# Row angles from ScalarE, coefficients ahead of column angles, row sines ahead of column sines in the first block of a four-layer model

## The edit

ScalarE makes the row angles `uG` with 16 scaled copies of `ang`, in place of four GpSimd products. GpSimd makes the coefficients directly after `ang16`, then the column angles. VectorE phases the rows right after group 0, then does one round of group 1, the column phase, a second round, the column product, and the last two rounds. ScalarE takes the row sines ahead of the column sines. GpSimd's turning of the rows (`pool_s4_turns`) is parted from the product with their decay (`pool_s4_rows`), and the copies for the second normalisation (`act_x2`) and the small products of layer 1's attention (`pe_fold1`, now in banks 0 and 1) are moved and parted. The lists of TensorE and ScalarE are put in a new order.

```diff
@@ -309,9 +309,10 @@
         LH = LA // 2 + 1
         ang16 = tmp[:, 5, :]
         vH, uG = part(arenaA, 0, D, LH), part(packed["dft"], 0, D, LB)
-        rH, hh4, eH = part(arenaB, 8416, D, LH), part(arenaA, 2176, D, LA), part(arenaA, 6272, D, LA)
+        rH, hh4, eH = part(arenaA, 2176, D, LH), part(arenaA, 2176, D, LA), part(arenaA, 6272, D, LA)
+        uG_ready = sem("uG_ready")
         gg4, sG, eG = (part(arenaB, 8416 + 2048 * i, D, LB) for i in range(3))
-        V_H, V_GC, V_GS, V_HH = 3, 4, 5, 6
+        V_GC, V_GS, V_H, V_HH = 3, 4, 5, 6
         s4_vec, s4_pe, s4_inverses = sem("s4_vec"), sem("s4_pe"), sem("s4_inverses")
@@ -528,8 +529,9 @@
             pe.wait_ge(s4_vec, 1)
             nc.tensor.matmul(bank[7][:, 0:D], V["avg"], dtd, start=True, stop=True).then_inc(s4_pe, 1)
-        A_ARE, A_ANG, A_VH, A_UG, A_GAIN = 2, 3, 4, 5, 6
-        E_TANH, E_ANG, E_H, E_X2, E_COLS, E_GC, E_GS, E_ROWS = 1, 2, 3, 4, 6, 7, 8, 9
+        A_ARE, A_ANG, A_GAIN, A_VH = 2, 3, 4, 5
+        x2_act = sem("x2_act")
+        E_TANH, E_ANG, E_H, E_GC, E_GS, E_COLS, E_ROWS = 1, 2, 3, 4, 5, 6, 7
         def vec_dt_row(dve):
             dve.wait_ge(s4_pe, 1)
@@ -540,14 +542,14 @@
             st.link(nc.vector.tensor_scalar(r, u, off, MAGIC, ALU.add, ALU.add))
             return nc.vector.scalar_tensor_tensor(out, r, MAGIC, u, ALU.subtract, ALU.subtract)
-        def vec_s4(dve, st):
+        def vec_s4_rows(dve, st):
+            dve.wait_ge(uG_ready, 1)
+            vec_phase(st, gg4, gg4, uG, V["quarter"]).then_inc(s4_vec, 1)
+            vec_phase(st, sG, sG, uG, V["off2"]).then_inc(s4_vec, 1)
+        def vec_s4_angles(dve, st):
             dve.wait_ge(s4_pool, A_VH)
             vec_phase(st, vH, rH, vH, V["quarter"]).then_inc(s4_vec, 1)
-            dve.wait_ge(s4_pool, A_UG)
-            dve.wait_ge(s4_vec, V_H)
-            vec_phase(st, gg4, gg4, uG, V["quarter"]).then_inc(s4_vec, 1)
-            vec_phase(st, sG, sG, uG, V["off2"]).then_inc(s4_vec, 1)
-            dve.wait_ge(s4_vec, V_GS)
         def vec_s4_columns(dve):
@@ -619,26 +621,35 @@
             L(ts(ang16[:], ang[:], float(LB), None, ALU.mult))
             L(ts(q[7][:], ang16[:], MAGIC, MAGIC, ALU.add, ALU.subtract))
             L(tt(ang16[:], ang16[:], q[7][:], ALU.subtract))
-            n = D // 4
+        def pool_s4_columns(pool):
+            tt, n = nc.gpsimd.tensor_tensor, D // 4
             for r in (slice(i * n, (i + 1) * n) for i in range(4)):
                 ins = tt(vH[:, r], bc(ang16[:, r], P, n, LH), V["iotaa"][:, 0:LH].unsqueeze(1).broadcast_to([P, n, LH]), ALU.mult)
             ins.then_inc(s4_pool, 1)
-            for r in (slice(i * n, (i + 1) * n) for i in range(4)):
-                ins = tt(uG[:, r], bc(ang[:, r], P, n, LB), V["iotab"].unsqueeze(1).broadcast_to([P, n, LB]), ALU.mult)
-            ins.then_inc(s4_pool, 1)
-        def pool_s4_rows(pool, st, slices):
-            L, tt = st.link, nc.gpsimd.tensor_tensor
+        def pool_s4_turns(pool, st, i):
+            L, tt, n = st.link, nc.gpsimd.tensor_tensor, D // 4
+            pool.wait_ge(s4_act, E_GS)
+            r = slice(i * n, (i + 1) * n)
+            gq, sq = gg4[:, r, :], sG[:, r, :]
+            tt(gq, gq, bc(al[:, r], P, n, LB), ALU.mult)
+            L(tt(sq, sq, bc(be[:, r], P, n, LB), ALU.mult))
+            L(tt(gq, gq, sq, ALU.add))
+        def pool_s4_rows(pool, i):
             pool.wait_ge(s4_act, E_ROWS)
-            for i in slices:
-                r = slice(i * D // 4, (i + 1) * D // 4)
-                gq, sq, n = gg4[:, r, :], sG[:, r, :], D // 4
-                tt(gq, gq, bc(al[:, r], P, n, LB), ALU.mult)
-                L(tt(sq, sq, bc(be[:, r], P, n, LB), ALU.mult))
-                L(tt(gq, gq, sq, ALU.add))
-                tt(gq, gq, eG[:, r, :], ALU.mult).then_inc(s4_pool, 1)
+            r = slice(i * D // 4, (i + 1) * D // 4)
+            nc.gpsimd.tensor_tensor(gg4[:, r, :], gg4[:, r, :], eG[:, r, :], ALU.mult).then_inc(s4_pool, 1)
+        def act_s4_phases(act):
+            act.wait_ge(s4_pool, A_ANG)
+            for b in range(LB):
+                ins = nc.scalar.activation(uG[:, :, b], ang[:], ACT.Copy, scale=float(S // 2 + b))
+            ins.then_inc(uG_ready, 1)
         def act_s4_tanh(act):
             act.wait_ge(s4_pool, A_ARE)
@@ -678,7 +689,7 @@
         def pe_kernel(pe, i):
             pe.wait_ge(s4_vec, V_HH)
-            pe.wait_ge(s4_pool, A_GAIN + 1 + i)
+            pe.wait_ge(s4_pool, A_VH + 1 + i)
             if i >= 2:
                 pe.wait_ge(kern_act, i - 1)
             per = 512 // LB
@@ -700,18 +711,17 @@
-        def act_x2(act):
+        def act_x2(act, b):
             act.wait_ge(twice_ready, 1)
-            for b in range(NB):
-                for t in range(b * TB, (b + 1) * TB):
-                    ins = nc.scalar.activation(tmp2[:, t, :], xn[:, t, :], ACT.Copy, scale=mv2[:, t:t + 1])
-                ins.then_inc(s4_act, 1)
+            for t in range(b * TB, (b + 1) * TB):
+                ins = nc.scalar.activation(tmp2[:, t, :], xn[:, t, :], ACT.Copy, scale=mv2[:, t:t + 1])
+            ins.then_inc(x2_act, 1)
         def pool_x2(pool, st, b):
             r = slice(b * TB, (b + 1) * TB)
-            pool.wait_ge(s4_act, E_X2 + b)
+            pool.wait_ge(x2_act, b + 1)
             pool.wait_ge(*loaded["rows"])
             st.link(nc.gpsimd.tensor_tensor(tmp2[:, r], tmp2[:, r], bm(V["g_in"], TB), ALU.mult))
             nc.gpsimd.tensor_tensor(tmp2[:, r], tmp2[:, r], bm(V["b_in"], TB), ALU.add).then_inc(x2_ready, 1)
@@ -1172,25 +1182,28 @@
         def pe_fold1(pe):
             pe.wait_ge(*loaded["l1"])
-            pe.wait_ge(s0_copy, NT)
-            nc.tensor.matmul(bank[2][0:DC, 0:D], V["wk1"], V["wq1"], start=True, stop=True).then_inc(fold1_mm, 1)
-            nc.tensor.matmul(bank[3][0:DC, 0:D], V["wv1"], V["wo1T"], start=True, stop=True).then_inc(fold1_mm, 1)
+            pe.wait_ge(ln_T, NB)
+            nc.tensor.matmul(bank[0][0:DC, 0:D], V["wk1"], V["wq1"], start=True, stop=True).then_inc(fold1_mm, 1)
+            nc.tensor.matmul(bank[1][0:DC, 0:D], V["wv1"], V["wo1T"], start=True, stop=True).then_inc(fold1_mm, 1)
+        def pe_fold1_ctx(pe):
             pe.wait_ge(fold1_copy, 2)
-            nc.tensor.matmul(bank[2][:, 0:NB * NC], a1[:], V["ctxT"][0:DC], start=True, stop=True).then_inc(fold1_mm, 1)
-            for b in range(NB):
-                ins = nc.tensor.matmul(bank[3][0:NC, b * D:(b + 1) * D], V["ctxT"][0:DC, b * NC:(b + 1) * NC], bm1[:], start=True, stop=True)
+            nc.tensor.matmul(bank[0][:, 0:NB * NC], a1[:], V["ctxT"][0:DC], start=True, stop=True).then_inc(fold1_mm, 1)
+            for b in range(NB):
+                ins = nc.tensor.matmul(bank[1][0:NC, b * D:(b + 1) * D], V["ctxT"][0:DC, b * NC:(b + 1) * NC], bm1[:], start=True, stop=True)
             ins.then_inc(fold1_mm, 1)
-            pe.wait_ge(fold1_copy, 4)
         def act_fold1(act):
             act.wait_ge(fold1_mm, 1)
-            nc.scalar.copy(a1[:], bank[2][0:DC, 0:D]).then_inc(fold1_copy, 1)
+            nc.scalar.copy(a1[:], bank[0][0:DC, 0:D]).then_inc(fold1_copy, 1)
             act.wait_ge(fold1_mm, 2)
-            nc.scalar.copy(bm1[:], bank[3][0:DC, 0:D]).then_inc(fold1_copy, 1)
+            nc.scalar.copy(bm1[:], bank[1][0:DC, 0:D]).then_inc(fold1_copy, 1)
+        def act_fold1_ctx(act):
             act.wait_ge(fold1_mm, 3)
-            nc.scalar.copy(m1[:], bank[2][:, 0:NB * NC]).then_inc(fold1_copy, 1)
+            nc.scalar.copy(m1[:], bank[0][:, 0:NB * NC]).then_inc(fold1_copy, 1)
             act.wait_ge(fold1_mm, 4)
-            nc.scalar.copy(vw1[:], bank[3][0:NC, 0:NB * D].rearrange("p (b d) -> p b d", b=NB)).then_inc(fold1_copy, 1)
+            nc.scalar.copy(vw1[:], bank[1][0:NC, 0:NB * D].rearrange("p (b d) -> p b d", b=NB)).then_inc(fold1_copy, 1)
         def pe_l1x(pe):
             for b in range(NB):
@@ -2264,7 +2277,9 @@
             pe_kernel(pe, 2)
             pe_film(pe, 0)
             pe_kernel(pe, 3)
+            pe_fold1_ctx(pe)
             pe_film(pe, 1)
+            pe.wait_ge(fold1_copy, 4)
             pe_dft_k(pe)
             pe_dft_x(pe, 0, range(TB))
             pe_nyquist(pe, 0)
@@ -2313,28 +2328,31 @@
             act_scores0(act, range(2))
             act_s4_angles(act)
             act_scores0(act, range(2, TB))
+            act_s4_phases(act)
             act_s4_decay(act, range(LA // 2))
             act_scores0(act, range(TB, TB + 2))
             act_s4_decay(act, range(LA // 2, LA))
             act_scores0(act, range(TB + 2, NT))
-            act_x2(act)
+            act_s4_turns(act)
             act_s4_columns(act)
-            act_s4_turns(act)
             act_s4_rows(act)
             act_exps0(act, 0)
             act_sums0(act, 0)
+            act_kernel(act, 0)
+            act_x2(act, 0)
             act_vfilm(act)
+            act_diag(act, 0)
+            act_kernel(act, 1)
+            act_exps0(act, 1)
```

(28 more changed lines are left out.)

## The program it belongs to

```python
def s4d(x, log_dt, A_re, A_im, C_re, C_im, D_skip):
    Bb, L, D = x.shape
    dt = jnp.exp(log_dt)
    A = A_re + 1j * A_im
    C = C_re + 1j * C_im
    dtA = dt[:, None] * A
    dC = C * (jnp.exp(dtA) - 1.0) / A
    powers = jnp.exp(dtA[:, :, None] * jnp.arange(L))
    K = 2.0 * jnp.einsum('dn,dnl->dl', dC, powers).real
    n = 2 * L
    Kf = jnp.fft.rfft(K, n=n, axis=-1)
...
x = x + _L0_xattn_ref(_layernorm(x, axis=-1), ctx_768, ...)   # holds s4d and an attention that keeps the 32 largest of 77 scores
x = x + _L0_ffn_ref(_layernorm(x, axis=-1), ...)
x = x + _L1_xattn_ref(_layernorm(x, axis=-1), ctx_768, ...)
x = x + _L1_ffn_ref(_layernorm(x, axis=-1), ...)
x = x + _L2_xattn_ref(ctx_768, _layernorm(x, axis=-1), ...)
x = x + _L2_ffn_ref(_layernorm(x, axis=-1), ...)
x = x + _L3_xattn_ref(_layernorm(x, axis=-1), ctx_768, ...)
x = x + _L3_ffn_ref(_layernorm(x, axis=-1), ...)
return x
```

## Where the time went without the edit

| what | us |
|---|---|
| time, median of 3 runs (lowest, highest) | 574.54 (573.05, 576.06) |
| the profiled execution: its own time | 575.28 |
| its span in the trace | 573.3 |
| busy in the span: TensorE, VectorE, ScalarE, GpSimd | 487.0, 381.3, 271.9, 154.1 |
| VectorE: four sorting rounds of group 0, start to end | 19.2 to 31.6 |
| VectorE: column phase, then row phases | 31.6 to 43.3 |
| GpSimd: coefficients `al`, `be` | 30.3 to 54.0 |
| TensorE: first of the four kernel parts starts; last starts | 59.9; 78.1 |
| TensorE: transform of the kernel starts | 84.2 |

### Its profile

One profiled execution on the slowest core, in us unless ns is written; L12 is line 12 of the kernel. 1 busy time (PEld: TensorE's weight loads), 2 busy tenths in 40 slices (PEclk: granted clock), 3 DMA queues, 4 the chain that ended last, 5 costly groups with the idle time before them and its releaser, 6 DMA issues. The chain is left out here.

```text
span 573.3 us, 9316 instructions
## 1 busy us (share of the span) xinstructions
PE 487.0 (85%) x3127; PEld 339.1 (59%) x3127; DVE 381.3 (67%) x1363; ACT 271.9 (47%) x841; POOL 154.1 (27%) x180
## 2 busy tenths in 40 slices
PE   3930699999988999988885859989999999599987
PEld 2310699896634666665562437657666666268845
DVE  4799979755673768627966447855544545679876
ACT  2788476513226666442361426641222221679653
POOL 4999972121227100013004601111000000110042
PEclk9755589999999999998798989999999999789999
DMA  7103000003270000000011030000000000000001
GB/s 272 43 1 147 2 2 2 1 1 146 81 341 1 3 1 2 1 1 1 11 38 30 12 88 1 2 1 1 2 1 0 1 0 1 2 1 1 2 0 38
DMA packets 8453, 18.37 MB, mean 32 GB/s; under 512 B 1171, under 2 KB 6611, under 8 KB 7894
## 3 DMA queue, kind: packets, MB, share of 16 engines
q1 hardware_dynamic: 8406, 17.78, 8.7%
HBM read 15.99 MB, written 1.79 MB: 31 GB/s over the span
## 5 line engine op out<-in xcount | busy, mean ns | idle before, releaser
L212 POOL TENSOR_SCALAR rtmp<-mv 128x4 f32<-128x4 f32 x22 | 5.1, 232 | 276.7 <-DVE mv L191 246.2
L1889 DVE TENSOR_TENSOR arenaB<-arenaB,bank 128x512 f32<-128x512 f32 x40 | 27.4, 687 | 52.4 <-PE bank L1818 52.4
L1840 ACT ACTIVATE arenaB<-bank 128x512 f32<-128x512 f32 x40 | 24.0, 599 | 78.4 <-PE bank L1817 76.2
L1829 PEld LDWEIGHTS bank<-arenaA,arenaB 128*128 128x128 f32 x320 | 38.7, 192 | 9.1 <-issue 8.6
L1817 PE MATMUL bank<-xnT,arenaA 128*128 128x512 f32 x80 | 41.1, 595 | 0.7 <-ACT xnT L262 0.7
L1818 PE MATMUL bank<-xnT,arenaA 128*128 128x512 f32 x80 | 40.9, 592 | 0.0
L1829 PE MATMUL bank<-arenaA,arenaB 128*128 128x128 f32 x320 | 38.8, 275 | 0.0
L255 PE MATMUL bank<-in_ctx 128*128 128x512 f32 (+1 forms) x100 | 35.6, 500 | 0.0
L2049 ACT ACTIVATE arenaB<-bank,arenaB 128x77 f32<-128x77 f32 x88 | 27.2, 354 | 5.4 <-DVE arenaB L2072 5.3
L1092 DVE TENSOR_REDUCE nmax<-bank 128x1 f32<-128x512 f32 x32 | 20.5, 684 | 13.2 <-PE bank L1035 13.2
L420 DVE MATCH_REPLACE8 arenaB<-arenaB 128x77 f32<-128x77 f32 x128 | 26.8, 224 | 0.0
(11 more groups left out here) (474 smaller groups left out, 1263.2 us busy)
## 6 DMA issues: line engine op xcount, KB each, us to landing
arenaA<-in_moe_dram SPq DMA_DIRECT2D x1, 3840.0 KB, 11.7
in_dft<-in_dft_dram SPq DMA_DIRECT2D x1, 2048.0 KB, 7.6
in_dft<-in_head_dram SPq DMA_DIRECT2D x1, 2048.0 KB, 7.6
arenaA<-in_l_dram SPq DMA_DIRECT2D x1, 2048.0 KB, 16.2
vw_scratch<-in_dft SPq DMA_DIRECT2D x32, 38.5 KB
arenaB<-vw_scratch SPq DMA_DIRECT2D x2, 576.0 KB, 4.8
in_rows<-in_rows_dram SPq DMA_DIRECT2D x1, 842.5 KB, 6.7
in_ctx<-in_ctx_dram SPq DMA_DIRECT2D x1, 653.0 KB, 5.6
```

What stands on the lines that cost most here:

```text
L1829: ins = nc.tensor.matmul(bank[4 + m % 3][:, q4 * P:(q4 + 1) * P], hid2[:, m % 2, c, q4 * P:(q4 + 1) * P], w[:, 2 * HE + c * P:2 * HE + (c ...
L1840: nc.scalar.activation(sil2[:, n % 3, :], bank[n % 2][:], ACT.Silu).then_inc(silu_ready, 1)
L1889: Vv.tensor_tensor(hid2[:, m % 2, c, :], sil2[:, n % 3, :], bank[2 + n % 2][:], ALU.mult).then_inc(hid_ready, 1)
```

## On the chip

Change in run time: +1.4%.

The changed kernel takes 581.68 us (median of 6 runs, 580.99 to 585.58) against 574.58 us for the kernel before (median of 6). The ratio of the mean times is 1.014, 95% interval 1.0115 to 1.0166. So the kernel is slower by about 1.4%, a small difference, but clear of the spread. The profiled execution took 585.58 us, its span is 583.7 us, and it is the slowest of the six: four of the six took 581.0 to 582.1 us.

What follows compares the result with a forecast made beforehand. The forecast took VectorE and the ScalarE steps waiting for its weights to bound the first block up to the transform. VectorE's 2.3 us of delay less 0.3 for less sharing gave plus 2.0: 576.5 us, between 571.5 and 579.5.

Steps and rivals of the forecast that it cites:

- What bounds this stretch: First block up to the kernel's transform: VectorE, busy nearly without a gap from 19 us, and ScalarE steps awaiting its weights.
- Coefficients beside the sorting, done at about 38 us: GpSimd's coefficients run beside VectorE's sorting and end near 38 us in place of 54.0.
- Kernel parts over 4 us earlier: TensorE's kernel parts over some 4 us earlier, but the attention weights end last ahead of the transform.
- VectorE waits 1.2 us for the angles and 1.1 us for the sines: VectorE waits 1.2 us before the column phase and 1.1 us before the column product: 2.3 us late at group 0's weights.
- Column product of 6.87 us as before: VectorE's product after the column sines, taken at its earlier time of 6.87 us.
- less sharing: Saving of 0.3 us taken off VectorE's delay for less sharing with GpSimd.
- ScalarE passes this delay on, one for one: ScalarE waits for group 0's weights, 2.3 us late, and passes that delay on to the transform.

## Looking back

### Why the prediction was wrong in size

The main cause of the slowdown (medians 574.58 to 581.68 us, ratio of the means 1.014) is that the attention weights of the first two groups, which end last ahead of the kernel's transform, are delayed at two places. The angle work in its new order makes the first group's weights 5.8 us late, and with ScalarE's new list the second group's scaled identities (identity matrices times the weights) 3.3 us late; the same list puts 2.3 us more between them and the second group's weighed sums. Added up that is 5.5 us. In the profiled execution TensorE went through most of the steps that follow the identities at 1.2 GHz, behind work that a late wait had held up, and that took 4.5 us more. The median has less of it, by an estimate 7.1 less 5.5 or about 1.6 us; no trace of a median execution shows it.

The numbers that show it: with the old lists of ScalarE and TensorE and the new angle work the kernel took 577.0 us, with the new lists and the old angle work 576.8 us, and the transform started 3.2 and 2.2 us later than before, where the changed kernel's started 10.1 us later in its profiled execution. With the changed kernel's ScalarE list altered only so that the second group's exponentials and sums stand ahead of the wait for the first group's weights, it took 577.2 us: moving two lines takes away 4.5 of the 7.1 us.

Step by step:

- **What bounds this stretch** (VectorE, and ScalarE's steps behind the weights, not the kernel parts): right for the changed kernel. With unused products ahead of the first three kernel parts these ran at full clock (6.25 in place of 10.42 us), and the time fell by only 1.1 us, within its uncertainty. For the kernel before it was not the whole path: ScalarE stood 5.07 and 1.66 us for the first two kernel parts, and took the first group's weights only 6.0 us after they were ready.
- **Coefficients beside the sorting, done at about 38 us:** right. They ended at 37.9 us, with 0.46 us for a 128x128 product up to 32.5 us, and 1.4 and 2.4 us for the two beside VectorE's phases.
- **Kernel parts over 4 us earlier:** wrong. Counted from the first sorting step the third part ended 0.8 us earlier (72.95 us by the stamps, 73.16 before) and the fourth 7.3 us later. The first part waited 28.5 us, and at the end for VectorE's column product (done at 62.5 us), which had been at 50.2.
- **VectorE waits 1.2 us for the angles and 1.1 us for the sines:** right in sum by luck, since 0.62 and 1.58 us make 2.2 in place of 2.3, with one wait half as long as forecast and the other half as long again.
- **Column product of 6.87 us as before:** this is a term that was mis-sized. It took 9.76 us. The change lets GpSimd turn two row parts with the coefficients ahead of the row decays, and puts that beside the product, which then lasts until GpSimd's next products begin. With those turns left out the product ended as these began: it took 4.91 us, 684 ns an instruction. In the changed kernel the median instruction took 1505 ns. The forecast took 0.3 us off for less sharing, where 2.9 us had to be added for more, and another 0.8 us for a small scaling of VectorE that took 0.97 us in place of 0.17. Group 0's weights were 5.8 us late, not 2.3. The Trainium skill, "SBUF — State Buffer", section "SBUF: two separate sides", says that a VectorE operation with two inputs in SBUF and a GpSimd operation that reads SBUF take the same pair of ports for a whole instruction, so that the one that comes second waits; this case agrees, with 684 against 1505 ns for such a VectorE product.
- **ScalarE passes this delay on, one for one:** this is the step that failed most. The delay of the first group's weights cost nothing at that group's identities: they start 52.6 us after the first sorting step both before and after the change, since before the weights lay ready from 65.8 to 71.8 us while ScalarE waited for kernel parts and did the second group's exponentials and sums. The cost comes behind them. The new list waits for the weights first (2.97 us of idling) and has 4.6 us of exponentials and sums to do afterwards, so that the second group's identities are 3.3 us late. With the old lists of ScalarE and TensorE and the new angle work they were 3.2 us late too, but by another way: there the weights were ready 3.0 us before ScalarE took them, and the kernel parts that it waits for began 4.4 us late. That the two sizes agree is chance. The forecast read the new list for order but priced none of it: not this, and not the scaled copies (1.28 us), the copies of the small products and the last copies for group 0, which now stand ahead of the second group's weighed sums and cost 2.3 us.
- **TensorE's clock:** not in the forecast. In the kernel before the clock was full from 76 us on. In the changed one TensorE stood 3.37 us for the weighed sums and ran at 1.2 GHz up to 92 us, with 3.60 us for the fourth kernel part in place of 2.20. With the new lists the way from the second group's identities to the transform took 12.45 us there, and 8.43 us with unused products ahead of the kernel parts, where the clock was full from 84 us on. It took 7.91 or 7.92 us in three kernels in which TensorE had the fourth kernel part done before or soon after these identities began; in one of them, with group 0's weighed sums moved ahead, their product still ran at half clock. So the 4.5 us need both the half clock and TensorE's late work. The Trainium skill, "TensorE: Matmul & The Clock Gate", section "What's actually happening", says that the throttled clock is the default and that activity releases it. That fits the kernel in which unused products ran ahead of the kernel parts (granted clock 1.00 there), but here TensorE was also busy without a gap from 62.5 to 72.95 us at a granted clock of 0.50, and for this kernel the measurement decides.

The likeliest time, 576.5 us, stood on 2.0 us, the sum of the waits less a saving. What was missing is the contention, the price of ScalarE's list, and TensorE's clock and late work.

Open: why two of the six executions took 585 us and four 581 to 582 us. The two have the lowest mean clocks, 0.902 and 0.906, so a later rise of the clock is likely, but only one of the six has a trace. Nor does a run split the 3.3 us in front of the second group's identities between waiting and contention: with the turns left out these identities came 5.4 us earlier, 2.1 us earlier than before the change, but that kernel also leaves out work.

### What to carry to other kernels

When an engine's list is put in a new order around a wait, price what comes after the wait: work that is ready should stand ahead of a wait whose producer has become later, or it is paid behind the wait. When work of GpSimd is moved, look up what VectorE does at its new time, not only whether it waits there. And count traces of different executions from a shared event, here the first sorting step, since one column such as "identities of group 1 to transform" then shows what of a delay lies ahead of an event and what behind it. Equal delays can still come by different ways, so follow the waits in each trace.

### What the runs showed of the hardware

- A VectorE product of two SBUF operands, 128x512 in float32, took 684 ns alone; the same eight instructions took 1505 ns in the median with GpSimd products beside most of them. VectorE's sorting steps left GpSimd at 0.46 us for a 128x128 product, while VectorE's phases drove that to 2.38 us.
- TensorE's granted clock stayed at 0.50 (1.2 GHz) through 10.4 us of back-to-back kernel parts in the changed kernel. With 11.9 us of unused products ahead of them the same kernel parts ran at 1.00 (2.4 GHz), and after a wait of 3.4 us the next products took 3.61 us, as at half clock.
- Executions of the changed kernel that were otherwise alike differed by up to 4.6 us (580.99 to 585.58), and their mean clocks lay between 0.902 and 0.935.
